# Table loads one round ahead, issued by ScalarE instead of SP, with the aggregation moved behind a dense step

## The diff under test

The loads of the tables (`load_tables`) move from SP's program to ScalarE's, with the same waits and the same six DMAs. In the order of the work, `T` of chunk `p + 1` moves from the last quarter of a round to its start; `P` phase 0 goes behind the first dense step; the Z matmuls of the previous chunk (`E` phase 4) go ahead of `P` phase 3 and its products (`E` phase 5) go right behind `P` phase 4; `E` phase 6 comes earlier, and so do the softmax phases of a group, whose list now begins in the last part of the round in which the last chunk's `E` phase 6 stands.

```diff
--- before.py
+++ after.py
@@ -122,11 +122,6 @@
         p, z = i - LAG, i - 1
         if i % GC == 0 and i // GC < GROUPS:
             order.append(("N", i // GC))
-        if i >= 2 and ((i - 2) % GC == GC - 1 and i - 2 < CHUNKS or i - 2 == CHUNKS - 1):
-            g = (i - 2) // GC
-            mid = [[("M", g, 1), ("M", g, 2)], [], [("M", g, 3), ("M", g, 4)], [], [("M", g, 5), ("M", g, 6)],
-                   [("M", g, 7)], [("M", g, 8)], [], [("M", g, 9), ("M", g, 10)], [], [("M", g, 11), ("M", g, 12)], [],
-                   [("M", g, 13), ("T", g * GC)]]
 
         def e(ph, c=i):
             if 0 <= c < CHUNKS:
@@ -145,20 +140,23 @@
             d(1, 0)
 
         last = p - 1
-        q(0)
-        dense(); after(); q(11, last)
+        if 0 <= p + 1 < CHUNKS and (p + 1) % GC:
+            order.append(("T", p + 1))
+        dense(); q(0); after(); q(11, last)
         q(1); e(0); after(); q(12, last)
-        q(2); q(3); e(4, z); q(4)
-        dense(); after(); q(13, last); e(5, z)
+        q(2); e(4, z); q(3); q(4); e(5, z)
+        dense(); after(); q(13, last)
         e(1); after(); q(5)
-        dense(); after(); q(6)
+        dense(); e(6, z); after(); q(6)
         if (i + 1) % GC == 0 and (i + 1) // GC <= GROUPS:
             order.append(("M", (i + 1) // GC - 1, 0))
         e(2); after()
-        if 0 <= p + 1 < CHUNKS and (p + 1) % GC:
-            order.append(("T", p + 1))
+        if 0 <= z < CHUNKS and (z % GC == GC - 1 or z == CHUNKS - 1):
+            g = z // GC
+            mid = [[("M", g, 1), ("M", g, 2)], [],
+                   [("M", g, 3), ("M", g, 4)], [], [("M", g, 5), ("M", g, 6)], [], [("M", g, 7)], [("M", g, 8)],
+                   [("M", g, 9), ("M", g, 10)], [], [("M", g, 11), ("M", g, 12)], [("M", g, 13)], [], [("T", g * GC)]]
         dense(); after(); q(7); q(8); q(9)
-        e(6, z)
         e(3); after(); q(10)
         if CHUNKS - RING < p < CHUNKS and (p % 2 == 1 or p == CHUNKS - 1):
             ring = (p % RING) // 2
@@ -476,16 +474,6 @@
                 s, number, _ = PLACES[b]
                 sp.wait_ge(out_done[s], 16 * (number + 1))
                 sp.sem_inc(dense_done, 1)
-
-            def load_tables(i):
-                par = i % 2
-                sp.wait_ge(tab_out, TAB_OUT[i // GC])
-                free(sp, agg_done, i - 1)
-                for a, rows in ((1, BC[par][:, 0, :]), (0, Ac[par][:, :]), (2, BC[par][:, 1, :])):
-                    for w in range(2):
-                        cols = slice(i * CHUNK + w * HC, i * CHUNK + (w + 1) * HC)
-                        sp.dma_start(rows[w * F:(w + 1) * F, :], tab[a, :, cols].unsqueeze(1).to_broadcast([K, R, HC])
-                                     ).then_inc(tab_in[par], 16)
 
             def spill(i):
                 sp.wait_ge(enormed, CT * (i + 1))
@@ -541,8 +529,6 @@
                             for k in range(K):
                                 sp.dma_start(tab[a, k, g * GS:SLOTS].rearrange("(t n) -> t n", n=P),
                                              ABC[k * GT:k * GT + LAST_GT, a, :]).then_inc(tab_out, 16)
-                elif it[0] == "T":
-                    load_tables(it[1])
                 elif it[0] == "P" and it[2] == 13:
                     spill(it[1])
 
@@ -877,6 +863,16 @@
                 v = XD[:, i % RING, u, :]
                 act.activation(v, v, ACT.Identity, bias=enmr[par][:, u:u + 1], scale=erstd[par][:, u:u + 1]).then_inc(enormed, 1)
 
+            def load_tables(i):
+                par = i % 2
+                act.wait_ge(tab_out, TAB_OUT[i // GC])
+                free(act, agg_done, i - 1)
+                for a, rows in ((1, BC[par][:, 0, :]), (0, Ac[par][:, :]), (2, BC[par][:, 1, :])):
+                    for w in range(2):
+                        cols = slice(i * CHUNK + w * HC, i * CHUNK + (w + 1) * HC)
+                        act.dma_start(rows[w * F:(w + 1) * F, :], tab[a, :, cols].unsqueeze(1).to_broadcast([K, R, HC])
+                                     ).then_inc(tab_in[par], 16)
+
             for it in ORDER:
                 if it[0] == "D":
                     b, m = it[1:]
@@ -886,6 +882,8 @@
                     normalise(it[1], it[2])
                 elif it[0] == "V":
                     deviation(it[1])
+                elif it[0] == "T":
+                    load_tables(it[1])
                 elif it[0] == "E":
                     edge(it[1], it[2])
                 elif it[0] == "M":
```

## What the kernel has to compute

```python
def _L0_gnn_ref(Z, U, Dmat, head_w, edge_index):      # Z (100000, 256), U (4, 256, 16), Dmat (256, 256)
    src, dst = (edge_index[0], edge_index[1])         # 125000 edges
    ZU = jnp.einsum('nd,kdr->knr', Z, U)
    zs = ZU[:, src, :]
    zd = ZU[:, dst, :]
    logits = (zs * zd).sum(-1) / scale                # scale = sqrt(16)
    seg_max = jax.vmap(lambda l: jax.ops.segment_max(l, dst, num_segments=N))(logits)
    exp_l = jnp.exp(logits - seg_max[:, dst])
    seg_sum = jax.vmap(lambda e: jax.ops.segment_sum(e, dst, num_segments=N))(exp_l)
    alpha = exp_l / (seg_sum[:, dst] + 1e-16)
    weighted = alpha[..., None] * zs
    agg = jax.vmap(lambda w_: jax.ops.segment_sum(w_, dst, num_segments=N))(weighted)
    w = jax.nn.softmax(head_w)
    ssa = jnp.einsum('k,knr,kdr->nd', w, agg, U)
    Z_half = (1.0 - C) * Z + C * ssa                  # C = ETA = 0.5, LAM = 0.1
    DZ = Z_half @ Dmat.T
    residual = Z_half - DZ @ Dmat
    grad_step = Z_half + ETA * (residual @ Dmat)
    return jax.nn.relu(grad_step - ETA * LAM)
x = _layernorm(x + _L0_gnn_ref(x, ...), axis=-1)
```

## Baseline

| | |
|---|---|
| median of 3 runs | 1818.39 us (1815.89 to 1819.07) |
| profiled execution | 1812.93 us, span 1811.1 us |
| PE busy | 1457.9 us, 80% of the span |
| DVE / ACT / POOL busy | 1035.8 / 915.5 / 626.8 us |
| chain that ended last, by engine | PE 52%, DMA 19%, DVE 12%, SPq 11% |
| the same, by line | PE L682 27%, DMA BC<-tab 17%, SPq L487 9%, PE L707 8% |

### Profiler output for the unedited kernel

One profiled execution on the slowest core, in us unless ns is written; L12 is line 12 of the kernel. 1 busy time (PEld: TensorE's weight loads), 2 busy tenths in 40 slices (PEclk: granted clock), 3 DMA queues, 4 the chain that ended last, 5 costly groups with the idle time before them and its releaser, 6 DMA issues.

```text
span 1811.1 us, 25053 instructions
## 1 busy us (share of the span) xinstructions
PE 1457.9 (80%) x8036; PEld 1187.3 (66%) x8036; DVE 1035.8 (57%) x3446; ACT 915.5 (51%) x1867; POOL 626.8 (35%) x667
## 2 busy tenths in 40 slices
PE   4799888878877787779777877877676689999994
PEld 3588766656656665567556655666455568888884
DVE  7565546545546556456455555465465557777774
ACT  1277554445435544355345444444343357777774
POOL 6176313222332233223322331330344442434424
PEclk7899988889888988898889888898887789999997
DMA  3087544455445544554554544553657678888876
GB/s 145 23 297 249 193 149 160 145 176 173 143 153 172 171 155 144 167 173 129 168 167 140 174 156 140 168 170 113 228 179 244 222 253 286 296 294 298 277 261 251
DMA packets 93677, 344.18 MB, mean 190 GB/s; under 512 B 16875, under 2 KB 39490, under 8 KB 68502
## 3 DMA queue, kind: packets, MB, share of 16 engines
q1 hardware_dynamic: 59706, 248.04, 40.0%
q0 software_dynamic: 33840, 94.54, 16.7%
HBM read 195.69 MB, written 149.84 MB: 191 GB/s over the span
## 4 chain that ended last, share of the span: by engine, by line
PE 52%; DMA 19%; DVE 12%; SPq 11%; issue 3%; ACT 2%; POOL 0%; DVEq 0%; ACTq 0%; POOLq 0%
PE bank L682 27%; DMA BC<-tab 17%; SPq L487 9%; PE bank L707 8%; PE bank L672 7%; PE bank L732 5%; DVE part_sum L1151 4%; PE bank L698 2%; DVE Zst L1143 2%; DMA tab<-ABC 1%; ACT xs L834 1%; DVE agg L1156 1%; PE bank L770 1%; DVE carry L1154 1%; SPq L473 1%
## 5 line engine op out<-in xcount | busy, mean ns | idle before, releaser
L682 PE MATMUL bank<-Md,xT 128*128 128x256 f32 x3136 | 753.9, 384 | 9.2 <-ACT xT L821 5.3
L682 PEld LDWEIGHTS bank<-Md,xT 128*128 128x128 f32 x3136 | 573.3, 193 | 75.2 <-ACT xT L821 7.9
L594 POOL DMA_INDIRECT XD<-in_x,dst_idx x196 | 185.9, 949 | 700.3 <-DMA outc<-XD 652.5
L834 ACT ACTIVATE xs<-xs,nmr,rstd 128x256 f32<-128x256 f32 x624 | 359.7, 592 | 83.2 <-DVE nmr L1051 83.2
L1027 DVE SCALAR_TENSOR_TENSOR xs<-bank,xs 128x512 f32<-128x512 f32 x312 | 213.7, 685 | 302.9 <-PE bank L682 302.6
L821 ACT ACTIVATE xT<-bank 128x512 f32<-128x512 f32 x392 | 231.1, 589 | 197.1 <-PE bank L672 196.6
L732 PE MATMUL bank<-G,agg 64*128 64x256 f32 x392 | 98.9, 653 | 282.6 <-DVE agg L1156 282.6
L732 PEld LDWEIGHTS bank<-G,agg 64*128 64x128 f32 x392 | 56.1, 309 | 310.3 <-DVE agg L1156 302.2
L847 ACT ACTIVATE Zst<-bank 128x512 f32<-128x512 f32 x49 | 29.3, 597 | 431.5 <-PE bank L707 431.5
L1143 DVE TENSOR_TENSOR Zst<-BC,Zst 128x512 f32<-128x512 f32 x49 | 33.9, 692 | 343.2 <-DMA BC<-tab 343.2
L587 POOL DMA_INDIRECT XS<-in_x,src_idx x196 | 185.9, 948 | 112.0 <-issue 55.4
(11 more groups left out here) (175 smaller groups left out, 1529.8 us busy)
## 6 DMA issues: line engine op xcount, KB each, us to landing
xs<-in_x SPq DMA_DIRECT2D x78, 1024.0 KB, 6.8
out<-xs SPq DMA_DIRECT2D x78, 1024.0 KB, 5.1
xdT<-in_x SPq DMA_DIRECT2D x20, 1024.0 KB, 6.8
outc<-XD SPq DMA_DIRECT2D x39, 512.0 KB, 5.5
XS<-outc POOLq DMA_DIRECT2D x39, 512.0 KB, 7.2
out<-xdT SPq DMA_DIRECT2D x19, 1024.0 KB, 9.0
BC<-tab SPq DMA_DIRECT2D x196, 64.0 KB
Ac<-tab SPq DMA_DIRECT2D x98, 64.0 KB
```

The source lines that it names most:

```text
L594: pool.indirect_dma_start(out=XD[:, r, u, :], out_offset=None, in_=x[:, :], in_offset=bass.IndirectOffsetOnAxis(ap=dst_idx[:, t:t + 1], ax ...
L682: mm = pe.matmul(ps[Y_BANK[y % NY]][:, u * D:(u + 1) * D], xT[n % XT][:, u, h, :], Md[:, h, :], start=h == 0, stop=h == HALVES - 1)
L834: act.activation(v, v, ACT.Identity, bias=nmr[par][:, t:t + 1], scale=rstd[par][:, t:t + 1]).then_inc(normed, 1)
```

## Forecast, written ahead of the run

Where both kinds of edge work run, TensorE together with the table loads was taken to set the end. From 1818 us, less 283 (wait) and 50 (clock), plus 20 (late copies) and 20 (scatters): about 1525 us, range 1480 to 1590.

## On the chip

New time over old: 0.8216, so faster.

| | before | after |
|---|---|---|
| time, us | 1818.46 (1815.89 to 1819.07, 4 runs) | 1494.87 (1491.26 to 1513.89, 4 runs) |
| span of the profiled execution | 1811.1 | 1489.5 |
| PE busy | 1457.9 | 1363.8 |
| PE not busy (span less busy) | 353.2 | 125.7 |

The kernel became faster: ratio 0.8216, 95% interval 0.8194 to 0.8238. One of the four runs of the kernel after, 1513.89 us, was in a slower state and is left out of this ratio, but not of the median in the table. In the two traces the span is 321.6 us shorter; 227.5 us of this is time in which TensorE was not busy, and 94.1 us is TensorE's own busy time, with the same 8036 matmuls.

What follows compares the result with a forecast made beforehand.

Steps and rivals of the forecast that it cites:

- main term: Stretch with both kinds of edge work: nearly all of TensorE's wait for the sums in agg goes, 282.6 us.
- nearly the whole wait for the sums goes, 283 us: TensorE's wait for agg: earlier loads hide the landing, about 7 us of TensorE work covers about 5 us of VectorE's.
- about half of the clock comes back, 50 us: TensorE's granted clock, 0.90 in these rounds: without gaps some 1 us back in each of 49 rounds.
- some of ScalarE's copies will be late, 20 us back: Issues on ScalarE, 3.5 us per round, fit its time but delay some copies that free TensorE's banks: 20 us lost.
- the strongest way to a slower kernel: ScalarE's issues take longer or block behind a new group's table store, 6.5 us per round over slack: about 1830 us; slower: 0.04.
- the scatters need their own time, 20 us back: Kernel's end: GpSimd waited only 66.8 us for the dense gate, so its scatters give back 20 us.
- clock term: TensorE's granted clock in the rounds: about half of the loss regained, 50 us.
- wait term: TensorE's wait for the sums in agg: nearly all of it removed, 283 us.

## Looking back

### Why the prediction was right, and where its terms were off

The prediction was 1525 us, in a range of 1480 to 1590; the kernel took 1494.87 us. The main term was right; the 30 us between the two come mostly from the clock, which gave back more than was set for it.

**The main cause is the lead of the table loads.** Before, the loads of a chunk were issued in the last part of one round and needed at the start of the next, so 48 times the issues, a landing (5.7 us in one traced round) and 3.3 us of VectorE work stood in a row, and TensorE ran out of work before they were through. VectorE's wait for the loads was 343.2 us before and is 4.6 after. With the loads alone moved a round ahead, SP still issuing them and everything else as before, the kernel took 1561.85 us in place of about 1817; with the loads alone put back late, the changed kernel took 1692.79 us. None of the other parts comes near: ScalarE as issuer alone gave 1794.79 us, SP as issuer in the changed kernel 1497.13 us, and the old order of the aggregation in it 1514.77 us. The parts don't add up in a simple way: the lead is worth 255 us alone, and its loss costs the changed kernel 198.

**The step "nearly the whole wait for the sums goes, 283 us" was right.** It fell by 282.6 - 13.0 = 269.6 us. The reason given for it was only partly right. I gave the reordering of the aggregation and the Z matmuls a large share; it was not needed. With these put back to their old places in the changed kernel the wait is 8.1 us in all: one dense step and two groups of edge gradients stand there too between the aggregation and the matmuls on the sums.

What helped beside the lead, and has no term in the prediction, is most likely the earlier softmax. The prediction lets all loads go a round ahead; but the first chunk of each group of five can't be loaded before its tables are stored. With the loads alone moved, TensorE still waited 65.9 us for the sums, some 6 us at each of the ten first chunks. In the kernel that adds the earlier softmax to this (with phase 6 of the edge part earlier too, and ScalarE as issuer), the wait is 8.1 us and the time 1514.77 in place of 1561.85 us. Which of the three does it was not tried alone; in the changed kernel the issuer made no difference. So the size of this term came out right with some luck: part of it is the work of a step that was not named.

**The step "about half of the clock comes back, 50 us" was too small.** TensorE's busy time fell by 94.1 us. I had set 1 us per round; the trace has about 2. The eight matmuls on the sums took 2.08 us after the wait and take 1.06 now, and the 16 Z matmuls took 2.90 or 2.54 behind them (2.49 to 3.61 in the rounds that I looked at) and take 1.88 now: in the round with 2.90 that is 1.0 + 1.0 = 2.0 us, and 48 times that is 98 us, close to the 94.1. A wait of 6 us on TensorE cost about 8. These are the windows behind one such wait in the kernel before; the third number from the end is the granted clock:

```profile
660.50:662.60 2.10, 2.09 (x10) 1.26 (x12) 1.35 (x5) 0.00 (x0) 0.94 (x1) 0.50 0.04 16
662.60:665.10 2.50, 2.50 (x17) 1.32 (x17) 1.29 (x2) 0.00 (x0) 1.89 (x2) 0.74 0.37 105
```

It is 0.50, the lower level of 1.2 GHz, in the 2.1 us right after the wait, and 0.74 in the next 2.5. In the ordinary rounds of the kernel after it is 1.00, where it was 0.90 on the mean. Half was a guess, and the rows of the kernel before held the whole figure: a tenth of the 20.1 busy us of a round is 2.0 us, and the tail showed that gapless work runs at 1.00.

**The step "some of ScalarE's copies will be late, 20 us back" was right in size, and wrong in place.** The wait for xT grew by 24.5 us, but not in each round: ordinary rounds have none. It is nearly all in the rounds that load the first chunk of a new group, where ScalarE must wait for the tables' own store: 12 waits, one of 8.8 us and the others of 3 us at most. The chain of one of 2.6 us, in the kernel after:

```profile
584.88 0.62 SPq L527
...
586.18 2.41 DMA tab<-ABC
...
588.61 0.52 ACTq L873
...
592.56 1.45 ACTq L873
...
594.10 0.61 ACT xT L807
...
594.75 3.30 PE bank L668 x8
```

VectorE finishes the coefficients, SP stores them, ScalarE is held in its program until they have landed, issues six loads in 5.4 us (588.61 to 594.01), and only then makes the copy for which TensorE stands still. The same eight matmuls take 3.30 us right after that and 1.73 in the gapless rounds. With SP as issuer this wait is 1.9 us in the whole kernel.

This was the mechanism that I gave as the strongest way to a slower kernel (issues that block behind the store of a new group). It exists, but about ten times in the kernel, not in each of 49 rounds. (Its price was also added up wrongly: 6.5 us in 49 rounds are 318.5 us, which on 1525 gives some 1843 us and not 1830.)

**The step "the scatters need their own time, 20 us back" named the right limit; its price here is about 10 us.** TensorE's idle time in the last 100 us of the span grew from 23.0 to 33.2. First scatter to last, the kernel before took 1803.2 - 1281.0 = 522.2 us, of which 66.8 were waits for the dense gate; the changed kernel took 1481.6 - 1005.0 = 476.6 us with 5.9 us of such waits. Without these waits that is 455.4 and 470.7 us, so the rest of GpSimd's time did not shrink. Its two largest waits after, which were 158.9 and 88.6 us before, and the scatters:

```profile
POOL XS L595 <- DMA out<-XS,out_idx: 171.8, 36, 9.5
POOL out L611 <- issue: 89.3, 192, 5.3
```
```profile
L611 POOL DMA_INDIRECT out<-XS,out_idx x156: 985/988/1373, 1005.0 to 1429.9; - x156
L611 POOL DMA_INDIRECT out<-XD,out_idx x40: 985/987/987, 1431.2 to 1481.6; - x40
```

So the gain can be split by the first scatter as well: it comes 276.0 us earlier, and what follows it is 45.6 us shorter, together the 321.6 us of the two spans. The scatters are not the only limit of the changed kernel: its chain reaches TensorE again at about 1417 us of 1489.5. But two kernels show that they are the limit just behind. With SP as issuer the last matmul on the sums starts 35.8 us earlier (1097.4 against 1133.2), yet the time stays at 1497.13 us, and TensorE is idle for 73.1 of the last 100 us. With the loads alone early the last matmul on the sums starts at 1164.0, 31 us later than in the changed kernel, but the time is 67 us longer, and TensorE is idle for 71.8 of the last 100 us. A kernel with fewer scatters was not tried, so this is read from the chain and the times, and not isolated.

**The sum.** On TensorE's side: wait for the sums -269.6, own busy time -94.1, wait for xT +24.5, wait for the softmax +7.5, and about +10 of other idle time, which is the growth at the end (33.2 - 23.0), so -321.6 us. Predicted was -283 - 50 + 20 + 20 = -293. The clock term was too small by 44 us and the wait term too large by 13; they cancel in part.

The Trainium skill, "DMA: Bandwidth & Descriptors", section "Rules for kernel authors", says to issue a DMA early, compute, and wait for its semaphore late. The trace agrees: only the lead was changed in one kernel, and 255 us went. The Trainium skill, "DMA: Bandwidth & Descriptors", section "Issuing engines are not separate DMA queues", says that starting DMAs from several engines saves no more than sequencer time. The runs agree with that too: a change of issuer moved the time by about 1% with late loads (ratio 0.9889, 0.9801 to 0.9976), and by nothing that can be told with early ones.

### What to carry to other kernels

When a chain shows a small DMA's landing in every round, look first at where in the program its issue stands: moving it a round ahead into a buffer that is already there twice is two lines, and here brought 255 us of about 320. Then look for the loads that can't move because what they read is not yet written: here one chunk in five, some 6 us each, until the work that writes it was moved ahead too. Count such a wait on TensorE at more than its length, since the matmuls behind it run slower as well (about 2 us for each 6 us wait here). An engine that both issues loads and makes copies for TensorE must not stand behind a store that has only just been issued: here that cost TensorE 29.8 us of waiting, though the time did not show it. And before trusting a gain on TensorE, measure what GpSimd's scatters at the end take by themselves: here, with the issuer put back, some 36 us gained on TensorE up to its last matmul on the sums came to nothing.

### What the runs showed of the hardware that I had not expected

- The late loads on ScalarE took longer than I counted. An issue of 64 KB takes 0.52 us in the median, but up to 2.2 us, and from the last issue to its landing there are 7.19 us in one traced round, against 5.72 in one of the kernel before. Issues, landing and VectorE's work took 14.75 us together, where I had counted 12.
- Issues on ScalarE run beside its running activations: in the kernel after, an issue starts at 618.13 us while an activation that began at 618.06 takes its 0.60 us. With ScalarE busy for only 10.82 of 17.5 us, six issues per round cost TensorE nothing in ordinary rounds; that the overlap is part of the reason is likely, but was not tried.

```profile
618.06 0.60 ACT L864 ACTIVATE XD<-XD,enmr,erstd 128x256 f32<-128x256 f32 x1 [1.58 <-DVE enmr L1179]
618.13 0.52 ACTq L873 DMA_DIRECT2D BC<-tab  x1
```
